# Graph attention layer: the scores in another PSUM bank, and a copy of ScalarE put ahead of a norm

### What does this kernel compute?

```python
def gat_layer(x, W, a, src, dst, n_nodes, concat):
    h = x @ W
    f = h.shape[-1]
    s_src = h @ a[:f]
    s_dst = h @ a[f:]
    score = s_src[src] + s_dst[dst]
    edge_e = jnp.exp(-jax.nn.leaky_relu(score, ALPHA))
    rowsum = jax.ops.segment_sum(edge_e, src, num_segments=n_nodes)
    msg = jax.ops.segment_sum(edge_e[:, None] * h[dst], src, num_segments=n_nodes)
    h_prime = msg / (rowsum[:, None] + EPS)
    return jax.nn.elu(h_prime) if concat else h_prime
...
heads = [gat_layer(x, W1[i], a1[i], src, dst, N, True) for i in range(W1.shape[0])]
x_ = jnp.concatenate(heads, axis=1)
h = gat_layer(x_, W2, a2, src, dst, N, False)
...
x = _layernorm(x + _L0_gnn_ref(x, edge_index, ...), axis=-1)
```

### Which lines change?

The scores go to columns 0 to 31 of bank 1, where x's transposes stood, instead of bank 3. PE's wait for the copy of g2 ahead of the scores and its wait for the scaled scores ahead of the third projection are dropped, and a wait for the scaled scores is put ahead of the transposes of the next x. ScalarE's copies of the third tile (`copy_xx`, `copy_g2`) are issued before the norm of the third chunk; before, the norm came first.

```diff
@@ -1018,7 +1018,7 @@
 
             def scores_of(turn):
                 dve.wait_ge(scores_psum, turn + 1)
-                scores = pb[3][0:P, 256:256 + U * HEADS]
+                scores = pb[1][0:P, 0:U * HEADS]
                 lr_flat = lr[:].rearrange("p u h -> p (u h)")
                 v.tensor_scalar(lr_flat, scores, 0.2, None, ALU.mult).then_inc(lr_half, 1)
                 dve.wait_ge(lr_half, turn + 1)
@@ -1388,6 +1388,8 @@
 
             def turn_x(turn, c, rows):
                 pe.wait_ge(xt_ready, turn * 2 + (c + 1))
+                if c == 0:
+                    pe.wait_ge(lr_ready, turn + 1)
                 for j in range(U):
                     last = te.transpose(pb[1][:, j * P:(j + 1) * P], rows[:, j], ident[0:P, 0:P])
                 last.then_inc(x_turned, 1)
@@ -1396,7 +1398,7 @@
                 pe.wait_ge(xt_ready, turn * 2 + 3)
                 for j in range(U):
                     for k in range(2):
-                        last = te.matmul(pb[3][0:P, 256 + j * HEADS:256 + (j + 1) * HEADS], xt[:, k, j * P:(j + 1) * P], wa[:, k],
+                        last = te.matmul(pb[1][0:P, j * HEADS:(j + 1) * HEADS], xt[:, k, j * P:(j + 1) * P], wa[:, k],
                                          start=(k == 0), stop=(k == 1))
                 last.then_inc(scores_psum, 1)
 
@@ -1458,12 +1460,10 @@
                 project(turn, 1)
                 if more:
                     key_row(turn + 1, turn + 2)
-                    pe.wait_ge(g2_ready, turn * U + (U + 2))
                     scores_of(turn + 1)
                 turn_xx(turn, 2)
                 if more:
                     heads(turn + 1, 0)
-                    pe.wait_ge(lr_ready, turn + 3)
                 project(turn, 2)
                 if more:
                     heads(turn + 1, 1)
@@ -1728,9 +1728,9 @@
                 if more:
                     exp_scores(turn + 1, 0)
                     exp_scores(turn + 1, 1)
-                norms(2)
                 copy_xx(turn, 2)
                 copy_g2(turn, 2, w)
+                norms(2)
                 norms(3)
                 copy_xx(turn, 3)
                 if more:
```

### What does the profiler show before the change?

How to read it: one execution, slowest core, us unless ns; L and a number is a source line. 1 busy time by engine, 2 the same in 40 slices (tenths; PEclk the granted TensorE clock), 3 DMA queues, 4 the chain that set the end, 5 groups by cost and what they waited for, 6 DMA issues and landing times.

```text
span 2071.5 us, 35415 instructions
## 1 busy us (share of the span) xinstructions
PE 1426.2 (69%) x8172; PEld 1109.6 (54%) x8172; DVE 1468.3 (71%) x4838; ACT 1092.3 (53%) x2973; POOL 1119.0 (54%) x1051
## 2 busy tenths in 40 slices
PE   7777488888888888865555513333333379999998
PEld 3566366666666666654434313333333357777776
DVE  8777768888888888846556545555555458888887
ACT  0667357777776767733333311111111159999998
POOL 2366554444444444337777677777777633333332
PEclk9888689999998989975555556666666789999999
DMA  4577333333333333311111123333333346555563
GB/s 122 236 302 281 126 121 121 121 121 120 120 122 119 121 121 121 101 43 44 44 45 43 42 56 60 58 60 58 55 59 60 75 140 201 199 202 199 198 203 125
DMA packets 134719, 246.68 MB, mean 119 GB/s; under 512 B 33639, under 2 KB 47721, under 8 KB 131734
## 3 DMA queue, kind: packets, MB, share of 16 engines
q1 hardware_dynamic: 94678, 195.17, 27.4%
q0 software_dynamic: 40000, 51.04, 12.1%
HBM read 118.15 MB, written 123.17 MB: 116 GB/s over the span
## 4 chain that ended last, share of the span: by engine, by line
PE 37%; issue 20%; POOL 17%; DVE 14%; DMA 6%; ACT 4%; POOLq 1%; DVEq 0%; ACTq 0%; SPq 0%
PE pb L1544 8%; PE pb L1537 8%; POOL xs_room L795 5%; DMA meta_tab<-row_stage,move_idx 4%; POOL x_tab L752 4%; POOL agg_tab L809 4%; PE pb L1405 4%; PE pb L1518 3%; PE pb L1430 3%; PE pb L1530 2%; DVE a_stat L915 2%; POOL g L742 2%; PE pb L1423 2%; PE pb L1328 2%; POOL meta_tab L668 2%
## 5 line engine op out<-in xcount | busy, mean ns | idle before, releaser
L695 POOL DMA_INDIRECT xin<-in_x_dram,slots_a x200 | 208.1, 1041 | 281.6 <-issue 256.9
L1518 PE MATMUL pb<-hot,same 128*128 128x128 f32 x800 | 148.9, 371 | 286.2 <-DVE hot L1255 254.9
L1518 PEld LDWEIGHTS pb<-hot,same 128*128 128x128 f32 x800 | 144.4, 284 | 290.4 <-issue 290.4
L795 POOL DMA_INDIRECT xs_room<-x_tab,slots_d x200 | 196.1, 981 | 63.0 <-issue 61.2
L1544 PE MATMUL pb<-w2m,hid_room 128*128 128x128 f32 x1568 | 191.2, 275 | 0.8 <-DVE ar L1291 0.8
L1537 PE MATMUL pb<-agg,w1m 128*128 128x512 f32 x392 | 188.2, 603 | 1.3 <-ACT agg L1824 1.3
L1544 PEld LDWEIGHTS pb<-w2m,hid_room 128*128 128x128 f32 x1568 | 182.9, 192 | 1.5 <-DVE ar L1291 1.0
L809 POOL DMA_INDIRECT agg_tab<-xs_room,e_rows x100 | 157.7, 1577 | 37.8 <-issue 29.9
L1812 ACT COPY xs_room<-pb 128x512 f32<-128x512 f32 x25 | 14.7, 586 | 306.1 <-PE pb L1518 306.1
L668 POOL DMA_INDIRECT meta_tab<-row_stage,move_idx x100 | 100.5, 1005 | 125.8 <-DVE move_idx L952 60.7
L1600 ACT ACTIVATE ar<-ar,a_bias,a_rstd 128x128 f32<-128x128 f32 x392 | 161.1, 485 | 0.0
(11 more groups left out here) (226 smaller groups left out, 3837.7 us busy)
## 6 DMA issues: line engine op xcount, KB each, us to landing
g_tab<-same SPq DMA_DIRECT2D x23, 1105.0 KB
agg_tab<-same SPq DMA_DIRECT2D x29, 872.0 KB
ax<-in_x_dram SPq DMA_DIRECT2D x98, 256.0 KB, 3.0
x_tab<-ar SPq DMA_DIRECT2D x98, 256.0 KB, 2.1
ar<-agg_tab SPq DMA_DIRECT2D x98, 256.0 KB, 2.9
out_dram<-xin SPq DMA_DIRECT2D x98, 256.0 KB, 2.4
ax<-x_tab SPq DMA_DIRECT2D x50, 256.0 KB, 2.7
ae<-x_tab SPq DMA_DIRECT2D x48, 256.0 KB, 2.7
```

The source lines that it names most:

```text
L695: gp.indirect_dma_start(out=rows[:, k, j], out_offset=None, in_=x, in_offset=bass.IndirectOffsetOnAxis(ap=slots_a[:, k, j, c:c + 1], axis= ...
L795: gp.indirect_dma_start(out=rows[:, k, j], out_offset=None, in_=x1_tab, in_offset=bass.IndirectOffsetOnAxis(ap=slots_d[:, k, j, c:c + 1], ...
L1518: last = te.matmul(pb[k][0:P, j * D:(j + 1) * D], same4[:, k, i, j * P:(j + 1) * P], msg2[:, 0, i, 0:D], start=(i == 0), stop=(i == U - 1))
```

### How fast was the old version?

| | before |
|---|---|
| time, median of 3 runs | 2074.02 us |
| profiled execution: its own time, span of the trace | 2073.21 us, 2071.5 us |
| VectorE (DVE) busy over the span | 1468.3 us, 71% |
| TensorE (PE) busy | 1426.2 us, 69% |
| ScalarE (ACT) busy | 1092.3 us, 53% |
| 520 to 620 us, inside layer 1: DVE, PE, ACT busy | 84.87, 84.30, 70.36 us |
| the same 100 us: granted TensorE clock, share of full | 0.93 |

### Did it help?

Run time went up by 0.93%.

The changed kernel took 2091.02 us (median of four runs, 2090.26 to 2097.80) against 2073.85 us: a ratio of 1.0093, 95% interval 1.0067 to 1.0118. It is slower by 17 us: on the other side of the forecast, and near the upper end of its range.

What follows compares the result with a forecast made beforehand. VectorE was taken to bound layer 1. The direct sum was about zero; a possible 8 us from the clock at the sums was weighed as about 3 us of gain, giving 2071 us, range 2048 to 2094.

Steps and rivals of the forecast that it cites:

- waits at one place: In layer 1, VectorE waits for ScalarE's copy of the next turn's first aggregate: 37.9 us in 15 turns, 2.53 us each.
- earlier scores and an earlier third projection buy VectorE nothing: PE's 0.80 us wait goes and the projection starts about 1.4 us earlier, yet the direct sum on the path is about zero.
- the clock at the sums: Shorter idle before the third projection may keep TensorE's clock up, cutting VectorE's wait from 2.53 to 2.22 us: 8 us.
- the turn of 25.4 us: Layer 1's turn, about 25.4 us, with VectorE's instructions back to back except at the wait for the first aggregate.
- a small gain, about 3 us: The weight given to the possible 8 us from the clock at layer 1's sums; chance of faster 0.36.
- The way to slower: Idle before the sums lowers the clock on sums, fourth projection and next heads: 0.9 us more, 22 us in all; chance 0.28.
- only moves forward: PE's work comes earlier, so PE idles about 2 us instead of 0.86 us before the sums, which can undo the gain.
- the idle time around the third projection: After 2.65 us of idle PE before the projection, the first pair of sums took 1.05 us, against 0.68 us elsewhere.

### Why was the prediction wrong?

**The main cause.** PE's removed wait of 0.80 us ahead of the scores was no cost but a shield. Without it the granted clock of the PE is at half on the first sums of the next turn in 20 of 23 turns, and these sums are the stretch of PE's work that VectorE waits for longest. Over those 23 turns half clock covers 52.4 us of the sums, 9.5 us in the kernel before. With that wait alone put back into the changed kernel it covers 15.3 us and the kernel took 2072.57 us, a ratio of 1.0005 to the kernel before; without the wait it took 2091.02 us, a ratio of 1.0093. The same holds over all eight kernels: half clock covers 15.3 us of the sums or less in the four that take the time of the kernel before, and 33.7 us or more in the four that are slower.

**What was right.** The prediction held that VectorE bounds the stage and waits at one place, where it needs the next turn's first aggregate and PE's sums and ScalarE's copy stand in front of it; that earlier scores and an earlier third projection buy VectorE nothing; and that only the clock at the sums was left to decide. In the main that stands: with ScalarE's new order alone the kernel before took 2068.88 us, the same as without (ratio 0.9999), and with 1.7 us of added matmuls before the sums the changed kernel was back at the time of the kernel before (2067.49 us, ratio 0.9998), though nothing else was changed. Two readings were rough: just behind that place VectorE waits another 0.69 us a turn for ScalarE, and the turn of 25.4 us is the kernel's good turn, where its mean is 25.86 us.

**The step that failed.** "I weigh it as a small gain, about 3 us." The term was the clock at the sums, and it came with the other sign. The gain was to be VectorE's wait for the first aggregate going from 2.53 us to 2.22 us in every turn; it went to 3.26 us, with up to 0.9 us more at ScalarE's `a_rstd` just behind, since the half clock also covers the fourth projection. The mean turn rose from 25.86 to 26.87 us, 1.0 us, over 22 turns 22 us. The way to slower named in the prediction had this mechanism and nearly the size (0.9 us a turn, 2096 us); it was given too little weight (0.28). That 2091.02 us lies inside the stated range is owed to the range's width and not to the forecast of a gain. The prediction noted that the work "only moves forward" and that idle time would collect before the sums. That is what happened: the idle time there is 2.28 us, where the turn read from the kernel before had 0.86 us.

**Which part did it.** The prediction tied the clock to the idle time around the third projection, and gave the removed pause before the scores no part in it. The runs lay the loss at the door of that pause. With the scores' new bank and waits but ScalarE's old order the kernel took 2100.46 us, the slowest of all that were run: the idle time was in one piece of 3.69 us before the projection, and half clock ran from there into the sums. The new copy order in fact took some of that off again: the ratio to the kernel before is 1.0149 without it and 1.0093 with it. And a gap of 2.28 us before the sums does not by itself decide: with the wait put back PE idles there too, at 14 of 15 seams between 420 and 800 us, 31.3 us in all. What differs is that with the pause the clock falls in part of the turns on the transposes and heads behind the scores, while VectorE has work of its own, in others not at all, and only in 8 of 23 turns for 1 us or more at the sums.

**A pause, not a delay.** With the scores held back by 0.86 us of added matmul work instead of idle time the changed kernel took 2098.00 us, a ratio of 1.0121, no faster than without that work. So the later start is not what protects the sums; only the idle pause did.

**The two levels of the clock.** The Trainium skill, in "TensorE: Matmul & The Clock Gate", section "What's actually happening", says that the throttled clock is the default state and that activity releases it, with 1.2 and 2.4 GHz as the only two levels in the three kernels that it measured for this. The traces here agree on the levels: 0.50 and 1.00 in the granted clock, 1.07 and 0.60 us for the same pair of matmuls. That activity releases the clock fits 1.7 us of added matmuls right before the sums, which then had the full clock in all 23 turns; but the same work one gap earlier left half clock on them in 21 of 23.

**What stays open.** Which turns have the fall is not settled: with the wait put back runs of four to six turns still lose up to 1.9 us each, with turns of 25.4 to 25.7 us between. What sets the moment of a fall was not tried, and so why a pause before the scores moves it away from the sums is not shown, only that it does.

### What carries over to other kernels?

Before a wait of an engine that is not the bottleneck is taken away, look where its idle time goes: on PE it may collect in front of the one serial stretch that others wait for, and half clock there costs the kernel its full length. Read the granted clock stretch by stretch over that serial part, since the mean misleads: 0.94 here in the slower kernel, 0.91 in the faster. Where such a loss is suspected, matmuls whose result is overwritten can be put right before the slow stretch: if the loss goes, the clock was its cause. If it stays, nothing follows; here the same means failed at two of three places.

### What did the runs show of the hardware?

A pause of 0.80 us on PE decided 17 us of the kernel, by where the clock fell and not by how much: over the 22 turns of layer 1 that were timed the clock was at half for 88.7 us before the change and 78.5 us after it. More work on an engine made the kernel faster (with 1.7 us of matmuls a turn before the sums the ratio to the kernel before went from 1.0093 to 0.9998), and the same work in the gap before it changed nothing (2092.07 us, ratio 1.0113).
